# Own buffers for the last three output tiles, another order in the last steps, and the gate projection of the first step behind the first scores

**Trace summary.** How to read it: one execution, slowest core, us unless ns; L and a number is a source line. 1 busy time by engine, 2 the same in 40 slices (tenths; PEclk the granted TensorE clock), 3 DMA queues, 4 the chain that set the end, 5 groups by cost and what they waited for, 6 DMA issues and landing times. The chain is left out here.

```text
span 1862.2 us, 29196 instructions
## 1 busy us (share of the span) xinstructions
PE 1815.0 (97%) x8264; PEld 1449.8 (78%) x8264; DVE 1295.5 (70%) x2518; ACT 1233.1 (66%) x2395; POOL 1315.3 (71%) x1071
## 2 busy tenths in 40 slices
PE   7989999999999999999999999999999999999995
PEld 6767878788788788878787888888878887878774
DVE  4675667677766676767677767776667676766675
ACT  4565667667666767676666766766676767666663
POOL 3236777687777767777688868777776777767673
PEclk9899999999999999999999999999999999999999
DMA  7222111111211212121343212121121212111112
GB/s 258 106 82 74 52 57 54 55 58 38 68 51 54 65 41 66 31 82 39 130 147 97 78 53 61 37 68 51 55 63 43 64 32 81 39 62 55 52 63 85
DMA packets 69804, 127.83 MB, mean 69 GB/s; under 512 B 7552, under 2 KB 8400, under 8 KB 69744
## 3 DMA queue, kind: packets, MB, share of 16 engines
q1 hardware_dynamic: 69024, 125.33, 21.4%
q0 software_dynamic: 720, 1.77, 0.3%
HBM read 114.23 MB, written 12.85 MB: 68 GB/s over the span
## 5 line engine op out<-in xcount | busy, mean ns | idle before, releaser
L497 PE MATMUL pO<-wh,yq 128*128 128x512 f32 (+1 forms) x1029 | 346.0, 397 | 8.0 <-DVE acc L1165 8.0
L1516 POOL TENSOR_TENSOR yq<-yw,yq 128x512 fp32r<-128x512 f32 x127 | 206.1, 1623 | 150.2 <-ACT yq L811 146.1
L1511 POOL TENSOR_TENSOR yw<-yw,s 128x512 f32<-128x512 f32 x128 | 165.2, 1291 | 182.0 <-ACT yw L811 182.0
L1526 POOL TENSOR_TENSOR wl<-raw,wh 128x512 fp32r<-128x512 f32 x214 | 272.6, 1297 | 0.0
L1123 DVE SCALAR_TENSOR_TENSOR pS<-pS,scal,dec 128x128 f32<-128x128 f32 x512 | 144.8, 351 | 167.5 <-PE pS L497 135.5
L497 PE MATMUL pQ<-xh,wh 128*128 128x512 f32 (+1 forms) x516 | 251.4, 487 | 0.0
L497 PEld LDWEIGHTS pO<-wh,yq 128*128 128x128 f32 (+1 forms) x1029 | 194.3, 189 | 54.2 <-issue 8.4
L497 PE MATMUL pG<-xh,wh 128*128 128x512 f32 (+1 forms) x516 | 213.3, 413 | 0.0
L497 PE MATMUL pG<-xh,wl 128*128 128x512 f32 (+1 forms) x516 | 203.7, 395 | 0.0
L497 PE MATMUL pO<-wl,yq 128*128 128x512 f32 x512 | 202.8, 396 | 0.0
L497 PE MATMUL pG<-xl,wh 128*128 128x512 f32 (+1 forms) x516 | 202.0, 391 | 0.0
(11 more groups left out here) (248 smaller groups left out, 4451.7 us busy)
## 6 DMA issues: line engine op xcount, KB each, us to landing
raw<-wstream SPq DMA_DIRECT2D x224, 256.0 KB, 2.9
gb<-decay_rows SPq DMA_DIRECT2D x128, 256.0 KB, 3.2
acc<-x SPq DMA_DIRECT2D x16, 256.0 KB, 7.0
fg<-gate_layer SPq DMA_DIRECT2D x16, 256.0 KB, 3.0
fx<-x SPq DMA_DIRECT2D x16, 256.0 KB, 3.8
out<-fg SPq DMA_DIRECT2D x16, 256.0 KB, 2.1
x_hi<-xh SPq DMA_DIRECT2D x2, 1024.0 KB, 5.7
x_lo<-xl SPq DMA_DIRECT2D x2, 1024.0 KB, 7.6
```

The source lines that it names most:

```text
L497: return nc.tensor.matmul(o, l, r, start=start, stop=stop)
L1511: tt(heads(yw[:, :]), heads(yw[:, :]), chunk_of(s_v, s), ALU.mult).then_inc(g_t, 1)
L1516: tt(yl[:, :], yw[:, :], yh[:, :].bitcast(F32), ALU.subtract).then_inc(g_yl, 1)
L1526: tt(slab(wl, k), part(raw, slot), slab(wh, k).bitcast(F32), ALU.subtract).then_inc(w_lo_done, 1)
```

**Starting point.**

| | before |
|---|---|
| median time, us (3 runs) | 1865.24 |
| lowest to highest, us | 1862.86 to 1865.49 |
| profiled execution, its own time, us | 1864.34 |
| span of the profile, us | 1862.2 |
| TensorE (PE) busy, us | 1815.0 (97%) |
| VectorE (DVE) busy, us | 1295.5 (70%) |
| ScalarE (ACT) busy, us | 1233.1 (66%) |
| GpSimd (POOL) busy, us | 1315.3 (71%) |
| bytes moved, MB | 127.83 |

**Reference program.**

```python
xn = layernorm(x)
q, k = rope(xn @ Wq.T), rope(xn @ Wk.T)      # 32 query heads, 8 key/value heads, D = 128
v = xn @ Wv.T
dt = softplus(xn @ Win.T + dt_bias)
G = cumsum(-exp(A_log) * dt)                 # inside chunks of 128 tokens
y = ((q @ k.T) * exp(G_i - G_j) * causal) @ (v * dt) + (q * exp(G)) @ state
y = y / sqrt(mean(y**2) + eps) * gnorm * silu(xn @ Wg.T)
s = y @ Wo.T                                 # summed over all heads
g = silu(xn @ kernel + bias + lora terms)
out = x + s * g
```

**Patch.** It does three things.

1. The last three output tiles (k = 13, 14, 15) get buffers of their own, in tables and staging buffers that are no longer used by then (`cosT`, `sinT`, `raw`), with semaphores of their own. Their loads and that of tile 12 are issued together in step 5 of the last group.
2. In the last group of each sequence the output tile is finished straight from PSUM: `finished` adds `acc` to `pO` in `pO`, and multiplies that by the tile of g, in place of `accumulate` and a later `product`. For chunks 0 to 2 of the last group and for the first sequence it stands where `accumulate` stood, at the end of the step; in steps 5 to 7 of the last group it stands where `accumulate` stood there, ahead of `gated`. In steps 5 to 7 ScalarE computes the squares of y before the high part of the previous chunk.
3. In the first step of all, the scores are issued before the gate projection, and the whole of the gate projection before the attention.

```diff
+        OWN = TILES - 3
+        LAST_SLAB = KERN + (BATCH * GROUPS - 1) * SLABS + QGKV + 3
+        own = [part(t, i) for t in (cosT, sinT, raw) for i in range(2)]
+        def fin_slot(k):
+            return k % 2 if k < OWN else 2 + k - OWN
+        def fin_tiles(k):
+            if k < OWN:
+                return fg[k % 2][:, :], fx[k % 2][:, :]
+            i = (k - OWN) * 2
+            return own[i], own[i + 1]
+        def fin_loaded(k):
+            return (k // 2 + 1) * 32 if k < OWN else 32
...
             def tile_back(j, c):
                 k = j * CH + c
-                if k >= 2:
+                if 2 <= k < OWN:
                     sp.wait_ge(out_out[k % 2], k // 2 * 16)
+                if k == OWN:
+                    sp.wait_ge(v_rope, after(ALL_STEPS - 1)); sp.wait_ge(w_lo_done, after(LAST_SLAB))
                 rows = slice((batch(j) * CH + c) * P, (batch(j) * CH + c + 1) * P)
-                sp.dma_start(fg[k % 2][:, :], gl_dram[rows, :]).then_inc(fin_in[k % 2], 16)
-                sp.dma_start(fx[k % 2][:, :], x[rows, :]).then_inc(fin_in[k % 2], 16)
+                q, r = fin_tiles(k)
+                sp.dma_start(q, gl_dram[rows, :]).then_inc(fin_in[fin_slot(k)], 16)
+                sp.dma_start(r, x[rows, :]).then_inc(fin_in[fin_slot(k)], 16)
...
-                    if end and s > 0:
+                    if last and s > CU:
+                        if s == CU + 1:
+                            for c_ in range(CH - 3, CH):
+                                tile_back(j, c_)
+                            tile_back(j, CU)
+                    elif end and s > 0:
                         tile_back(j, s - 1)
...
-            tile_back(BATCH - 1, CH - 1)
             store(BATCH - 1, CH - 2)
             store(BATCH - 1, CH - 1)
...
                         queries(t + CU, h, usb, weights(2 * h))
                         if h == 2:
                             keys_transpose(un, usb)
+                        if late:
+                            scores(t, s, u)
                         gates_begin(t + CU, h, usb, weights(2 * h + 1))
                     if late:
-                        scores(t, s, u)
+                        gates_end(h, usb)
                     attention(t, s, K + s, u, pY, (v_yg, after(t - 1)))
-                    if ahead:
+                    if ahead and not late:
                         gates_end(h, usb)
...
                         if s < KEPT:
                             weighted_hi(K + s)
+                        y_square(t, y_bank(s, last))
                         y_hi(t - 1)
-                        y_square(t, y_bank(s, last))
...
-            def product(j, c):
+            def finished(j, c):
                 k = j * CH + c
-                dve.wait_ge(v_acc, after((j + 1) * GROUPS * CH - CH + c))
-                dve.wait_ge(fin_in[k % 2], (k // 2 + 1) * 32)
-                q = fg[k % 2][:, :]
-                tt(q, acc[:, c * 512:(c + 1) * 512], q, ALU.mult).then_inc(fin_m, 1)
+                t = (j + 1) * GROUPS * CH - CH + c
+                dve.wait_ge(pe_o, after(t)); dve.wait_ge(v_acc, after(t - 1))
+                tt(pO[:, :], pO[:, :], acc[:, c * 512:(c + 1) * 512], ALU.add).then_inc(fin_s, 1)
+                q = fin_tiles(k)[0]
+                dve.wait_ge(fin_in[fin_slot(k)], fin_loaded(k)); dve.wait_ge(fin_s, after(k))
+                tt(q, pO[:, :], q, ALU.mult).then_inc(v_acc, 1)
...
-                        accumulate(t - 2, s - 2, False)
+                        finished(j, s - 2)
                         gated(t - 1, y_bank(s - 1, last))
                         if s < KEPT:
                             weighted_lo(K + s)
                         squares_lo(t)
-                        product(j, s - 2)
                         continue
...
-                    if end and s >= 2:
-                        product(j, s - 2)
...
+                    if end and s > 0 and not (last and s == CU):
+                        finished(j, s - 1)
+                    elif begin and j > 0 and s == 0:
+                        finished(j - 1, CH - 1)
+                    elif not (first and s == 0) and not (last and s == CU):
                         accumulate(t - 1, (s - 1) % CH, begin and s > 0)
                 if last:
                     prepared_tile(j, CH - 1)
                     gated(T + CH - 1, y_bank(CH - 1, last))
                     dve.wait_ge(a_yh, after(T + CH - 1))
                     minus(yl[:, :], yw[:, :], yh[:, :]).then_inc(g_yl, 1)
-                    accumulate(T + CH - 2, CH - 2, False)
-                    product(j, CH - 2)
+                    finished(j, CH - 2)
...
             def finish(j, c):
                 k = j * CH + c
-                pool.wait_ge(fin_m, after(k))
-                tt(fg[k % 2][:, :], fg[k % 2][:, :], fx[k % 2][:, :], ALU.add).then_inc(fin_a, 1)
+                pool.wait_ge(v_acc, after((j + 1) * GROUPS * CH - CH + c))
+                q, r = fin_tiles(k)
+                tt(q, q, r, ALU.add).then_inc(fin_a, 1)
```

More of the change, by code:

```diff
@@ L227, in build @@
         x_back = [sem(f"x_back{i}") for i in range(2)]
-        fin_in = [sem(f"fin_in{i}") for i in range(2)]
+        fin_in = [sem(f"fin_in{i}") for i in range(5)]
         cum_out = sem("cum_out")
         gl_out = [sem(f"gl_out{i}") for i in range(2)]
-        out_out = [sem(f"out_out{i}") for i in range(2)]
+        out_out = [sem(f"out_out{i}") for i in range(5)]
         pe_names = ("scores", "qproj", "oproj", "y", "kproj", "vproj", "cstate", "sumsq", "ktrans", "vtrans",
@@ L255, in build @@
             sem("gl_" + n) for n in ("ax", "ax_hi", "ax_lo", "pe", "z", "clamp", "exp", "ln", "sigm", "gated")]
-        fin_m, fin_a, fin_p = sem("fin_mul"), sem("fin_add"), sem("fin_last")
+        fin_s, fin_a, fin_p = sem("fin_sum"), sem("fin_add"), sem("fin_last")
         block = ctx.enter_context(nc.Block())
@@ L359, in store @@
                 sp.wait_ge(fin_a, after(k))
-                sp.dma_start(out[(batch(j) * CH + c) * P:(batch(j) * CH + c + 1) * P, :], fg[k % 2][:, :]
-                             ).then_inc(out_out[k % 2], 16)
+                sp.dma_start(out[(batch(j) * CH + c) * P:(batch(j) * CH + c + 1) * P, :], fin_tiles(k)[0]
+                             ).then_inc(out_out[fin_slot(k)], 16)
             def x_unit_back(u):
@@ L487, in _ @@
                 sp.sem_inc(passed, 1)
-                sp.wait_ge(out_out[i], TILES // 2 * 16)
+                sp.wait_ge(out_out[i], (OWN + 1 - i) // 2 * 16)
+                sp.sem_inc(passed, 1)
+            for i in range(2, 5):
+                sp.wait_ge(out_out[i], 16)
                 sp.sem_inc(passed, 1)
@@ L1105, in _ @@
         def _(dve):
-            credit(dve, dve_sems + [ln_stat, ln_mv, ln_xn, ln_xl, ax_lo, gl_z, gl_c, fin_m])
+            credit(dve, dve_sems + [ln_stat, ln_mv, ln_xn, ln_xl, ax_lo, gl_z, gl_c, fin_s])
             tt = nc.vector.tensor_tensor
@@ L1220, in prepared_tile @@
                 a = acc[:, c * 512:(c + 1) * 512]
-                dve.wait_ge(v_acc, after(ALL_STEPS - CH - 1)); dve.wait_ge(fin_in[k % 2], (k // 2 + 1) * 32)
-                tt(a, a, fg[k % 2][:, :], ALU.mult).then_inc(fin_p, 1)
+                dve.wait_ge(v_acc, after(ALL_STEPS - CH - 1)); dve.wait_ge(fin_in[fin_slot(k)], fin_loaded(k))
+                q, r = fin_tiles(k)
+                tt(a, a, q, ALU.mult).then_inc(fin_p, 1)
                 dve.wait_ge(fin_p, 1)
-                tt(a, a, fx[k % 2][:, :], ALU.add).then_inc(fin_p, 1)
+                tt(a, a, r, ALU.add).then_inc(fin_p, 1)
             def last_tile(j, c):
                 k = j * CH + c
-                q = fg[k % 2][:, :]
+                q = fin_tiles(k)[0]
                 dve.wait_ge(pe_o, after(ALL_STEPS - 1)); dve.wait_ge(fin_p, 2)
@@ L1281, in steps @@
                         weighted_lo(K + s)
-                    if end and s >= 2:
-                        product(j, s - 2)
[L1284 to L1288, removed]
+                    if begin and j > 0 and s == 1:
+                        dve.wait_ge(v_acc, after(T - 1))
+                        nc.vector.memset(acc[:, (CH - 1) * 512:CH * 512], 0.0)
                     squares_lo(t)
@@ L1293, in steps @@
                         key_rope(U + s // CU + 1, usb)
-                    if not (first and s == 0) and not (last and s == CU):
+                    if end and s > 0 and not (last and s == CU):
[3 more added lines that the diff above has]
+                    elif not (first and s == 0) and not (last and s == CU):
                         accumulate(t - 1, (s - 1) % CH, begin and s > 0)
```

**After the run.** The edit hardly moved the run time (-0.34%).

| | before | after |
|---|---|---|
| median time, us (6 runs each) | 1864.70 | 1857.94 |
| lowest to highest, us | 1862.39 to 1865.49 | 1855.97 to 1860.66 |
| ratio of the times, 95% interval | | 0.9966 (0.9953 to 0.9979) |
| profiled execution, its own time, us | 1864.34 | 1860.66 |
| span of the profile, us | 1862.2 | 1858.5 |

The kernel is 6.8 us faster by the medians (0.36%). The profiled execution is the slowest of the six, so its span shows only 3.7 us; its prologue, whose code is unchanged, ended 2.2 us later than that of before.

The account below looks back on a forecast made before the run. TensorE was taken to bound nearly the whole kernel except the first step and last four. Gains 4.4 + 3.3 + 1.4 - 0.6 = 8.5 us gave 1856.7 us from 1865.2, range 1853.3 to 1860.8.

Parts of the forecast that it names:

- the first step: First step of the kernel: scores issued six matmuls earlier bring their chain forward, shortening TensorE's 2.70 us wait; 1.4 us gain.
- the end: Before the last output product: own buffers remove a 5.1 us delay, an added dependent operation costs 0.7; net 4.4 us gain.
- the three steps: Steps 5 to 7, last group: squares ahead of the copy, shorter PSUM finish earlier; 1.1 us each, 3.3 us gain.
- feared loss: Last group: loading four tiles at once may delay tile 12 slightly; minus 0.6 us.
- The clock of the last twelve matmuls: Last output product: 4.87 us against 2.95 for the preceding twelve; gap ahead shrinks, no gain counted, though 2 us possible.
- The way to the other side: Last steps: late loads stall VectorE on tile 12, squares first delays copies; over 9 us lost, 1868 us; slower 0.03.

**Why the prediction was right in direction and size, and where its terms missed.**

The main cause of the measured 6.8 us is the wait for buffers at the end: the store of tile 13 (2.01 us) and the load for tile 15 (2.92 us) stood one after the other ahead of the last output product, and own buffers, whose loads for tile 15 are issued at 1820.5 us instead of 1845.9, take both out. With this part alone put into the kernel before it ran 5.0 us faster (ratio 0.9971, 0.9961 to 0.9982). Everything else in the change together gave 1.8 us: the changed kernel with the shared buffers put back took 1862.5 us against 1864.3 (ratio 0.9990, 0.9981 to 1.0000, just at the edge of no change). In its trace the last output product starts 1.8 us earlier than before, counted from the scores of step 4 of the last group.

The prediction was 8.5 us of gain, a time of 1856.7 us in a range of 1853.3 to 1860.8; measured were 6.8 us and 1857.9, against a median before that is 0.5 us lower with six runs than with the three it was reckoned from. That the total came so near is partly luck. In the pair of profiled executions, which differ by 5.9 us past the prologue, the first step (1.6 us off), the end (0.95), the three steps (0.25) and the clock in step 4 and in the last product (0.6 each) fell short by 4.0 us, while 0.8 us in the middle that nobody had counted, and 0.6 us of feared loss that did not come, made up for 1.4. Point by point:

- **The end, 4.4 us net of one added VectorE operation.** The forecast was that VectorE, no longer held up by the loads for tile 15, takes up the scaled last chunk at once. Right in mechanism, somewhat large: from the product of tile 14 to that of tile 15 the kernel took 10.92 us before and 7.47 after, 3.45 us. The added operation cost what was said (6.71 us with own buffers alone and the old single operation, 7.47 with two; forecast 0.7). Two things were not in the sum, and together they account for the 0.9 us that are missing. The preparation of the last tile moved into the time of GpSimd's work: VectorE's additions and multiplications of two SBUF operands took 1.71 and 1.66 us there, not 0.69, and GpSimd's two operations 1.74 and 1.73 us, not 1.30, so that GpSimd had scaled the last chunk 3.27 us after the start of the product of tile 14, not 2.92. And ScalarE's copy of the last chunk (at 1846.30, its input ready at 1845.78) had to wait for the output product of tile 14, which ran at the lower clock (0.65) and took 4.49 us where it had taken 2.95. That wait alone would have set the time here; where the product ran at the full clock, in the kernel with idle matmuls, it was gone, the slower operations were what remained, and the same stretch took 7.04 us. The Trainium skill, page "SBUF — State Buffer", section "SBUF: two separate sides", says that a VectorE operation with two SBUF inputs and a GpSimd operation that reads SBUF exclude each other for a whole instruction. The trace agrees in that each took longer where they overlapped, while the product whose other input is read from PSUM took 0.69 us beside a GpSimd operation of 1.28 us (1829.67 and 1829.22), both at their usual length.
- **Steps 5 to 7, 3.3 us,** from computing the squares before the copy of the previous chunk and from finishing the output tile earlier and shorter. Measured 3.05 us (26.62 to 23.57), or 2.4 us when step 4 is taken in (36.80 to 34.38), whose slower end hands part of its loss to the steps behind it. As foretold, GpSimd's low part is what releases the output products: it ends 0.10 us before each of the three. The split was not foretold: with the copy again ahead of the squares the three steps took 25.00 us, so squares first gives 1.4 us and the finish of the output tile 1.6.
- **The first step, 1.4 us,** from issuing the scores ahead of the gate projection. This is the step of the prediction that failed: it moved the wait of TensorE and took the clock behind it as unchanged. The sum of squares did come 1.36 us earlier, but TensorE then stood 3.03 us in one piece, and the next 3.8 us of matmuls ran at a granted clock of 0.55 and took the gain back: from the query projection of the first step to the scores of the second it took 16.00 us against 15.84. In two other profiled executions with the same first step the clock stayed at 1.00 after a wait just as long, and the stretch took 14.4 us. In the old order the clock fell as well, to 0.59 behind the wait of 2.70 us, but ahead of the sum of squares, where TensorE had to wait 0.39 us anyway. Putting the old first step back changed nothing that can be measured (1856.6 us). Leaving the second half of the gate projection behind the attention, which cuts the wait into 1.32 and 1.64 us, gave 14.39 us at a clock of 1.00, in one profiled execution.
- **Eight loads at once, minus 0.6 us,** as a delay of tile 12. It did not come: VectorE multiplied tile 12 right after its addition, 0.80 us from start to start like the others.
- **The clock of the last twelve matmuls, counted as no gain.** It was a loss of 0.6 us in the profiled execution (5.47 against 4.87 us), and part of a larger one. The wait ahead of them shrank as forecast (about 3.4 us; 3.00 measured, 7.97 before), but the clock behind it was 0.50. Step 4 ran at 0.50 too, and from its scores to the next output product took 10.81 us (10.18 before). With idle matmuls in three waits the clock stayed at 1.00 in all of them, and the kernel took 1853.2 us, 4.7 us less; the kernel that only leaves the second half of the gate projection of the first step behind the attention took as little, 1853.1 us, without any idle matmul, so how much of the 4.7 us is theirs stays open. The miss of 1.7 us in the sum is no larger than what the clock takes and gives between executions.
- **Not in the prediction:** 0.4 to 0.8 us in the middle. In the profiled executions the changed kernel lags by 2.33 us just before the boundary of the two sequences (scores at 1010.49 against 1008.16) and by 1.64 three steps on (1051.21 against 1049.57). The finish from PSUM stands there too and is the cause as far as the runs tell: from the scores of step 1 to those of step 4 of the last group the two kernels without it took 1633.94 and 1633.99 us, the six with it 1633.15 to 1633.54.
- **The way to the other side,** that loads landing late and delayed copies would cost over 9 us, did not occur: no wait of VectorE for a load is left in the last steps.

**What to carry to other kernels.**

Where the last tiles of a kernel go through alternating buffers, look for store, reload and use in a row in the chain of waits: tables and staging buffers that are dead by then are free space, and the piece is worth what the chain shows, less what moves onto it. When a wait of TensorE is only moved, ask how long it is in one piece: here two waits of 1.3 and 1.6 us kept the clock in the one execution seen, one of 3.0 us sometimes did not. Ask also what stands behind the wait: slow matmuls ahead of another wait cost nothing, on the path they cost their whole length. With effects of 1 to 2 us on a time that varies by 4, compare stretches between events of the trace, and read the granted clock of each, before a total is taken as a verdict.

**What the runs showed of the hardware.**

The same wait of TensorE, 3.03 us in one execution and 3.04 in another, at the same place of the program, was followed by a granted clock of 0.55 and of 1.00. A wait of 2.70 us, in the kernel before, was followed by 0.59. What the lower level costs at one place is read from executions at either level: 1.6 us in the first step, 2.1 in step 4, 2.4 in the last product. The spread of the changed kernel, 1855.97 to 1860.66 us, is of that size, though the clock at these places need not be all of it: the prologue, with the same code in every kernel, reached the query projection of the first step at 158.18 us in the profiled execution of the changed kernel and at 155.95 to 156.62 in the other seven. The Trainium skill, page "TensorE: Matmul & The Clock Gate", section "What's actually happening", says that what the clock gate looks at does not restart with the kernel, so that the number of slow matmuls differs from run to run; by that the same wait may or may not cost something, and the traces agree. With twelve, eight and ten idle matmuls of 128x512 in the waits the clock stayed at 1.00 behind all three in the one profiled execution, and no stretch became longer by them.
